# A macaron transformer on one core: the local layers' residual taken group by group, and the order of three engines in them changed

### What does this kernel compute?

```python
x = x + 0.5 * ffn(layernorm(x))              # 1
x = x + distance_attention(layernorm(x))     # 2
x = x + 0.5 * ffn(layernorm(x))              # 3
x = x + 0.5 * local(layernorm(x))            # 4
x = x + causal_attention(x)                  # 5, normalises by itself
x = x + 0.5 * local(layernorm(x))            # 6

def local(x):                                # two layers, 8 heads of 64, window 64
    for l in range(2):
        h = shift_token(x)                   # second half of the row from the token before
        q, k, v = split(h @ wqkv[l])
        q, k = l2norm(q) * qs, l2norm(k) * ks
        q, k = rotary_xpos(q, k)
        x = x + softmax(band(q @ k.T)) @ v @ wo[l]      # this and the previous window
        h = layernorm(shift_token(x)) @ w1[l] + b1[l]
        a, g = split(h)
        x = x + (a * gelu(g)) @ w2[l] + b2[l]
    return x
```

### Which lines change?

Five things change. In the local stages the X addition of a group (`finish`) runs on VectorE at r = 1 of the step in which the group's second layer ends; in the first local stage it also takes that group's moments, in the second the sync engine stores that group's 256 KB to the output. The log and exponential of the norms of the tile of r = 2 move from r = 3 to the end of r = 2, ahead of the Gelu table load. The order of some jobs changes: `weighted` and `attention_out` at r = 0 come first, as at r = 3; the group's turns (`t1`, `columns`) go behind the turns of the probabilities; GpSimd floors before it adds the rotation; VectorE reduces the norms before the rotation's products. In the causal stage the mask tile is converted on ScalarE, and PE waits for it after the first products. The moments for the second local stage have a block of their own. Semaphore declarations, the two small buffers of the new moments and the changed signature are left out here.

```diff
@@ -82,6 +82,19 @@
                 if twice:
                     act.wait_ge(rstd_ready, 3)
                     act.activation(c.deviation[:], c.second[:], ACT.Sqrt, bias=c.eps[:]).then_inc(deviation_ready, 1)
+        clear()
+
+
+def row_moments(nc, c):
+
+    with ExitStack() as st:
+        sem, clear = semaphores(nc, st, first=200)
+        stats_ready = sem("stats_ready")
+        moments_ready = sem("moments_ready")
+        with nc.Block() as block:
+            @block.vector
+            def _(dve):
+                tile_moments(dve, c, range(NT), stats_ready, moments_ready, 0)
         clear()
 
 
@@ -928,10 +948,19 @@
                     sp.dma_start(v_mix[64:P, a.j, :], v[0:64, a.j, :]).then_inc(v_mixed[a.j], 16)
                     sp.dma_start(v_mix[0:64, (a.j + 1) % G, :], v[64:P, a.j, :]).then_inc(v_mixed[a.j], 16)
 
+                def store(a):
+                    first = a.g - GROUPS
+                    sp.wait_ge(x_ready, first + 1)
+                    sp.sem_inc(rows_seen, 1)
+                    sp.dma_start(out_d.rearrange("(t p) d -> p t d", p=P)[:, bass.ds(first * G, G), :],
+                                 c.X[:, bass.ds(first * G, G), :]).then_inc(stored, 16)
+
                 def ticks(step, depth):
                     for r in range(G):
                         if mixing := tile(step, r, 1, depth):
                             mix_values(mixing)
+                        if r == 2 and out_d is not None and (ended := group(step, DOWN, depth)) and ended.depth:
+                            store(ended)
                         if r == 0 and (ahead := group(step, -1, depth)):
                             load_hs(ahead)
                         if r == 3 and (behind := group(step, 1, depth)):
@@ -940,6 +969,8 @@
                 sp.wait_ge(cleared, 1)
                 load_hs(group(0, 0, None))
                 over_steps(sp, ticks)
+                if out_d is not None:
+                    sp.wait_ge(stored, 16 * GROUPS)
 
             @block.gpsimd
             def _(pool):
@@ -1021,8 +1052,8 @@
                         if r == 1 and (ffn := group(step, FFN, depth)):
                             deviations(ffn)
                         if own := tile(step, r, 0, depth):
+                            floor_norms(own)
                             rotated(own)
-                            floor_norms(own)
 
                 pool.memset(edge[:], 0.0)
                 for b in range(B):
@@ -1161,11 +1192,11 @@
                         own, turned, out = tile(step, r, 0, depth), tile(step, r, PT, depth), tile(step, r, OT, depth)
                         scored, last = tile(step, r, TQ, depth), tile(step, r, 1, depth)
                         ffn, ending = group(step, FFN, depth), group(step, DOWN, depth)
-                        if r == 3 and out:
+                        if r in (0, 3) and out:
                             weighted(out, last)
                         if own:
                             qk(own, ffn if r == 3 else None)
-                        if r < 3 and out:
+                        if r in (1, 2) and out:
                             weighted(out, last)
                         if scored:
                             tq(scored)
@@ -1183,14 +1214,14 @@
                             project(out)
                         if scored:
                             scores(scored)
+                        if r == 2 and ffn:
+                            t3(ffn, out)
+                        if turned:
+                            pt(turned, ffn if r == 3 else None)
                         if r == 3 and (ahead := group(step, -1, depth)):
                             if out:
                                 pe.wait_ge(h1_ready, out.t + 1)
                             t1(ahead)
-                        if r == 2 and ffn:
-                            t3(ffn, out)
-                        if turned:
-                            pt(turned, ffn if r == 3 else None)
                         if r == 0 and ending:
                             down(ending, out)
                         if r == 2 and ffn:
@@ -1280,13 +1311,13 @@
                         if r == 3 and ffn:
                             gates(ffn, 0)
                             gates(ffn, 1)
-                        if r == 3 and out:
+                        if r in (0, 3) and out:
                             attention_out(out)
                         if own:
                             squares(own)
-                        if r < 3 and out:
+                        if r in (1, 2) and out:
                             attention_out(out)
-                        if last := tile(step, r, 1, depth):
+                        if r != 3 and (last := tile(step, r, 1, depth)):
                             inverse_norms(last)
                         if scored:
                             heads(scored)
@@ -1295,8 +1326,6 @@
                             act.preload_act_table_set("natural_log_exp_and_others")
                         if own:
                             values(own)
-                        if r == 3 and (ahead := group(step, -1, depth)):
-                            columns(ahead)
                         if r == 2 and ffn:
                             centred(ffn)
                             t3(ffn)
@@ -1304,8 +1333,12 @@
                             normalised(later)
                         if turned:
                             turned_out(turned)
+                        if r == 3 and (ahead := group(step, -1, depth)):
+                            columns(ahead)
                         if scored:
                             exp(scored)
+                        if r == 2 and own:
+                            inverse_norms(own)
                         if r == 2 and ffn:
                             act.preload_act_table(ACT.Gelu)
 
@@ -1328,15 +1361,15 @@
                     cos4 = cosine[:].rearrange("p (a h d) -> p a h d", a=2, d=D)
                     sin4 = sine[:].rearrange("p (a h d) -> p a h d", a=2, d=D)
                     dve.wait_ge(sq_ready, a.t + 1)
+                    if known(a.t, 2):
+                        dve.wait_ge(floor_ready, 3 * a.t - 3)
+                    dve.tensor_reduce(norm2[:, a.j % 2, :], sq[:].rearrange("p (h d) -> p h d", d=D), AX.X, ALU.add)\
+                       .then_inc(norm2_ready, 1)
                     if known(a.t, 1):
                         dve.wait_ge(rot_ready, a.t)
                     dve.tensor_tensor(cos4, qk, table(0, 0, D), ALU.mult).then_inc(turn_ready, 1)
                     dve.tensor_tensor(sin4[:, :, :, 0:32], qk[:, :, :, 32:64], table(1, 0, 32), ALU.mult).then_inc(turn_ready, 1)
                     dve.tensor_tensor(sin4[:, :, :, 32:64], qk[:, :, :, 0:32], table(1, 32, 64), ALU.mult).then_inc(turn_ready, 1)
-                    if known(a.t, 2):
-                        dve.wait_ge(floor_ready, 3 * a.t - 3)
-                    dve.tensor_reduce(norm2[:, a.j % 2, :], sq[:].rearrange("p (h d) -> p h d", d=D), AX.X, ALU.add)\
-                       .then_inc(norm2_ready, 1)
 
                 def tops(a):
                     scores = bank_qs[:].rearrange("p a (h k) -> p (a h) k", k=P)
@@ -1375,6 +1408,24 @@
                     rows = H[:, bass.ds(row(a.g), G), :]
                     dve.wait_ge(down_ready, a.g + 1)
                     dve.tensor_tensor(rows, bank_ty.rearrange("p (g e) -> p g e", e=P), rows, ALU.add).then_inc(out_ready, 1)
+
+                def finish(a):
+                    first = a.g - GROUPS
+                    rows = H[:, bass.ds(row(a.g), G), :]
+                    xs = c.X[:, bass.ds(first * G, G), :]
+                    dve.wait_ge(out_ready, a.g + 1)
+                    dve.scalar_tensor_tensor(xs, rows, 0.5, xs, ALU.mult, ALU.add).then_inc(x_ready, 1)
+                    if out_d is None:
+                        dve.wait_ge(x_ready, first + 1)
+                        dve.sem_inc(x_stats_seen, 1)
+                        for j in range(G):
+                            dve.bn_stats(x_stats[:, j, :], c.X[:, bass.ds(first * G + j, 1), :].rearrange(flat)).then_inc(x_stats_ready, 1)
+                        dve.wait_ge(x_stats_ready, G * first + G)
+                        dve.sem_inc(x_stats_seen, 1)
+                        for j in range(G):
+                            dve.bn_aggr(x_means[:, j, :], x_stats[:, j, :]).then_inc(x_means_ready, 1)
+                        dve.wait_ge(x_means_ready, G * first + G)
+                        dve.tensor_copy(c.moments[:, bass.ds(first * G, G), :], x_means[:]).then_inc(x_moments_ready, 1)
 
                 def ticks(step, depth):
                     for r in range(G):
@@ -1397,14 +1448,11 @@
                             out(ending)
                         if r == 0 and ffn:
                             row_moments(ffn)
+                        if r == 1 and (ending := group(step, DOWN, depth)) and ending.depth:
+                            finish(ending)
 
```

(39 more changed lines are left out.)

### Where does the old version spend its time?

One profiled execution on the slowest core, in us unless ns is written; L12 is line 12 of the kernel. 1 busy time (PEld: TensorE's weight loads), 2 busy tenths in 40 slices (PEclk: granted clock), 3 DMA queues, 4 the chain that ended last, 5 costly groups with the idle time before them and its releaser, 6 DMA issues. The chain is left out here.

```text
span 3556.3 us, 74663 instructions
## 1 busy us (share of the span) xinstructions
PE 3178.3 (89%) x26564; PEld 1944.6 (55%) x26564; DVE 1968.0 (55%) x4010; ACT 2314.3 (65%) x3920; POOL 1442.1 (41%) x1765
## 2 busy tenths in 40 slices
PE   7899999869999999659999999999997889999995
PEld 5322222636666666436666666666664565666663
DVE  4200000457777777355555556555565677777773
ACT  2799999347777777535555555555554577777773
POOL 1100000166666666323333333333332666666662
PEclk9899999989999999879999999999999899999998
DMA  1222221111111111000000000000000111111111
GB/s 32 34 39 39 35 39 25 65 31 37 35 34 37 37 36 30 16 12 7 6 9 6 9 6 9 6 7 8 6 9 4 36 34 34 37 36 35 35 32 34
DMA packets 121534, 90.39 MB, mean 25 GB/s; under 512 B 79872, under 2 KB 98944, under 8 KB 121216
## 3 DMA queue, kind: packets, MB, share of 16 engines
q1 hardware_dynamic: 121056, 87.70, 11.4%
q10 hardware_dynamic: 288, 0.13, 0.0%
HBM read 17.52 MB, written 2.10 MB: 6 GB/s over the span
## 5 line engine op out<-in xcount | busy, mean ns | idle before, releaser
L1857 POOL TENSOR_SCALAR e<-e,inv 128x768 f32<-128x768 f32 (+7 forms) x512 | 376.7, 748 | 758.8 <-DVE inv L1749 758.8
L1820 ACT ACTIVATE e<-e,nmax 128x768 f32<-128x768 f32 (+7 forms) x512 | 395.4, 772 | 428.5 <-DVE e L1744 425.9
L1744 DVE TENSOR_SCALAR_CACHE_REDUCE e<-slot 128x768 f32<-128x768 f32 (+7 forms) x512 | 376.2, 754 | 242.4 <-PE slot L1633 242.4
L648 ACT ACTIVATE e<-slot 128x1024 f32<-128x1024 f32 x512 | 472.5, 1087 | 11.8 <-PE slot L584 11.7
L976 POOL TENSOR_TENSOR prob<-prob,inv_total 128x1024 f32<-128x1024 f32 x128 | 242.9, 1898 | 341.5 <-DVE inv_total L1353 341.5
L1737 DVE COPY eT<-slot 128x512 f32<-128x512 f32 (+3 forms) x384 | 238.8, 622 | 233.1 <-PE slot L1644 233.0
L1644 PE MATMUL slot<-ident,e 128*128 128x128 f32 x2304 | 332.7, 280 | 8.5 <-DVE eT L1737 3.5
L1627 PE MATMUL slot<-key,q 64*128 64x512 f32 (+3 forms) x1536 | 317.2, 517 | 19.1 <-ACT v L1807 12.7
L1002 POOL TENSOR_TENSOR rot<-cosine,sine 128x1024 f32<-128x1024 f32 x128 | 302.3, 2362 | 40.2 <-DVE sine L1335 39.8
L1644 PEld LDWEIGHTS slot<-ident,e 128*128 128x128 f32 x2304 | 252.9, 141 | 92.0 <-issue 68.4
L599 PE MATMUL slot<-e,v 128*32 128x512 f32 x2048 | 277.7, 615 | 0.4 <-ACT e L648 0.4
(11 more groups left out here) (169 smaller groups left out, 6309.1 us busy)
## 6 DMA issues: line engine op xcount, KB each, us to landing
v_mix<-v SPq DMA_DIRECT2D x256, 128.0 KB, 2.3
w_qkv<-in_causal_w_dram SPq DMA_DIRECT2D x32, 192.0 KB, 2.4
query<-q_hi SPq DMA_DIRECT2D x128, 32.0 KB
keys<-q_hi SPq DMA_DIRECT2D x128, 32.0 KB
query<-q_lo SPq DMA_DIRECT2D x128, 32.0 KB
keys<-q_lo SPq DMA_DIRECT2D x128, 32.0 KB
hs<-H SPq DMA_DIRECT2D x32, 128.0 KB
h1s<-H SPq DMA_DIRECT2D x32, 128.0 KB
```

The costliest lines, as they stand in the source:

```text
L648: act.activation(e[n % E_RING][:], c.slots[n % RING][:].rearrange(flat), ACT.Exp, scale=2 * SCALE).then_inc(e_ready, 1)
L1744: dve.tensor_scalar(e[n % RING][h][:, 0:cols], c.slots[h][:].rearrange(flat)[:, 0:cols], -1.0, None, ALU.mult, ALU.min, accum_out=nmax[:, ...
L1820: act.activation(part, part, ACT.Exp, bias=nmax[:, n, h:h + 1], scale=-1.0, accum_out=total[:, n, h:h + 1]).then_inc(e_ready, 1)
L1857: pool.tensor_scalar(part, part, inv[:, n, h:h + 1], 1.0, ALU.mult, ALU.mult).then_inc(scaled, 1)
```

### How long did it take before?

| | before |
|---|---|
| median of 3 runs | 3562.2 us |
| the profiled execution, its own time | 3558.11 us |
| its span | 3556.3 us |
| PE / DVE / ACT / POOL busy over the span | 89% / 55% / 65% / 41% |
| granted TensorE clock, mean | 0.971 |
| one group of the second local stage, 3026.97 to 3072.72 us | 45.75 us |
| PE / DVE / ACT / POOL busy in it | 42.20 / 33.82 / 33.52 / 30.52 us |
| table loads of ScalarE from 2900 to 3400 us (11 groups) | 55, of 1.28 us each |
| PE at r = 3 behind the query product: L1069, L1147, L1062, L1123, L1079, L1085, by the chain's durations | 1.02 + 1.88 + 0.86 + 0.89 + 0.43 + 1.03 us |
| X additions at the end of a stage, L1407 | 4.63 us |
| moments ahead of the causal stage, L45 and L48 | 6.28 + 2.20 us |

### What happened to the run time?

The edit saved 1.5% of the run time.

| | before | after |
|---|---|---|
| median | 3560.69 us (4 runs) | 3506.61 us (4 runs, 3502.79 to 3509.28) |
| ratio | | 0.985, 95% interval 0.9833 to 0.9867 |
| profiled execution, its own time | 3558.11 us | 3507.85 us |
| its span | 3556.3 us | 3506.0 us |
| ACT busy over the span | 2314.3 us | 2200.7 us |

The account below looks back on a forecast made before the run. PE, busy 42.20 of 45.75 us a group, was to absorb most of ScalarE's removed work. 54 + 11 + 9.5 - 10 - 1.5 = 63 us, 66 with filling and draining: 3496 us, range 3450 to 3532.

Parts of the forecast that it names:

- The mechanism that it put first: Local stages: three table loads of 1.28 us a group leave the chain of waits; PE's own queue takes back most.
- The strongest way to no gain: Log and exponential each load a table at their new place: 82 us back on the chain, about 3578 us.
- a net of 0.85 us a group: Tick r = 3: probability turns start 2.0 us earlier, PE waits about 1.1 us for their copy; net gain 0.85 us.
- 0.85 us a group to flooring before the rotation and reducing the norms first: Tick r = 2: ScalarE's 1.13 us and VectorE's 0.77 us waits go; PE reaches the FFN's turns about 0.85 us sooner.
- The forecast's 54 us for all groups: Local stages: the gains at r = 3 and r = 2, together 1.7 us a group, over 32 groups.
- The ends: Last stage end: smaller X addition and store, 11 us less; ahead of the causal stage 11 us less, minus 1.5.
- the separate moments block: Moments for the second local stage in their own block: costs some 2 us more.
- filling and draining: Filling and draining were to add a little, taking the summed gain from 63 to 66 us.
- about 2.2 us of VectorE work, of which 1.1 us fits a wait: 10 us more: First local stage: eight groups get this added VectorE work in the stream, costing 10 us in all.
- the causal mask saves under 1: Causal stage: the changed handling of the mask saves less than 1 us.

### Why the forecast held, and where its terms missed

The change made the kernel 54 us faster (3560.7 to 3506.6 us); the forecast was 66 us, 3496 us, within its range of 3450 to 3532 us. The mechanism that it put first was right. That the sum came so near is in part luck: the moments in the stream and the filling cost 10 and 7 us more than forecast, and the causal mask gave about 7 us that were not forecast.

The main cause is the move of the log and exponential from between the Gelus to the tick before. With that part alone undone the kernel takes 3561.7 us, so it is worth 55 us, all of the gain; the other parts, without it, cancel to about zero. Three table loads of 1.28 us left the chain in each group of four tiles. Of their 3.85 us only 1.9 counted. The forecast said that only a part would: PE has work of its own between the query product and the probability turns. That work ends 5.8 us behind the product, and with the loads the turns started after 8.0. The Trainium skill, page "ScalarE: Activation LUTs", section "Table sets: the hidden batching unit", counts one load for a log and an exponential in one set; at their new place the trace agrees, with no load of their own, behind one that had brought the set in the last tick of the step before. At the old place, between the Gelus, it does not: there the trace showed two, one ahead of each, and the measurement decides. The strongest way to no gain, two loads at the new place, did not happen.

For the last tick of a step (r = 3) the forecast put a net of 0.85 us a group, with 1.1 us lost because PE waits for the copy of the turned probabilities. That wait is there, 1.03 us. What the forecast did not draw is that the old order has no such wait once the loads are gone, as PE makes the next query product during that copy: with the weighted values behind the query product and the group's turns ahead of those of the probabilities again, and all the rest of the change kept, the kernel takes 3478.6 us, 28 us less. The new order is a loss of 0.8 us a group (43.58 for 42.77 us).

For the tick before it (r = 2) the forecast gave 0.85 us a group to flooring before the rotation and reducing the norms first. Undone alone it costs 1.55 us a group and 23 us in all. Both waits (0.77 us of VectorE for the rotation, 1.13 us of ScalarE for the floor) went away as said. What the term left out is that it hangs together with the move of the logarithm: at the end of r = 2 the logarithm needs that tile's own floor, and with the floor behind GpSimd's rotation of 2.36 us it starts 1.52 us later behind the softmax totals (10.14 for 8.62 us), and the Gelu load with it.

The forecast's 54 us for all groups is then 16.5 + 27.2 us measured where no moments are taken in the stream, and 11.3 us in the other seven intervals when the moments are taken out: 55 us. The ends were right, too: 10.8 us at the last one (forecast 11), 9.3 ahead of the causal stage (forecast 9.5), 2 us for the separate moments block. A few us were expected from filling and draining; filling the stages cost 4.1 us instead. While the pipeline fills, VectorE's reduction of the norms (1.22 us) stands ahead of the products that free the query product's bank: PE waits 3.05 and 3.81 us for them before the second and third query products, where it waited 1.94 and 1.86. After these longer waits its clock was lower as well: from 740 to 760 us the mean granted clock was 0.67 of full speed, for 0.86 before, and the two products ran at or near 1.2 GHz (3.65 and 3.78 us, where the kernel before took 2.57 and 1.98). With only the norms and the floor put back the first stage fills 2.5 us sooner; with only the order of the turns and the weighted values put back it is 2.4 us.

Apart from these sizes, two steps failed. The first is the forecast's "about 2.2 us of VectorE work, of which 1.1 us fits a wait: 10 us more", for the eight groups that are added to X and give their moments in the first local stage. The seven intervals from the ninth group on are 20.3 us longer than without the moments. The sum of 2.2 us is what the four operations take undisturbed (0.69 + 0.87 + 0.38 + 0.17 us). But the copy of a group's moments, 128 x 8, takes 0.17 us only alone; beside GpSimd's rotation it takes 1.45 to 1.58 us and ends within 0.04 us of it. With that copy moved behind the softmax totals, the kernel takes 3493.5 us, 13 us less: two thirds of the loss hung on its place. With the moments out of the stream it takes 3491.3 us. Taking them in the stream saves about 5.4 us at the stage's end and costs 20.3. The kernel with both the old order and the moments out of the stream was not run.

The second is "the causal mask saves under 1". The conversion that ran on VectorE took 9.08 us beside GpSimd's addition of 8.81 us, both started within 0.02 us, and PE waited for it; on ScalarE it takes 0.61 us. The causal stage's first exponential comes 7.2 us sooner. PE's wait for the mask also moved behind its first products, but in the changed kernel the mask is ready at 1536.10 us, 0.4 us after the first product starts, so that move is worth 0.4 us at most. The causal stream itself is then 3.5 us longer: in its first 15 us the granted clock, a mean over stretches at 1.2 and at 2.4 GHz, was 0.80 of full speed after the change and 0.89 before, in the next 15 us 0.97 and 1.00. By an estimate from these shares that is (0.09 + 0.03) x 15 = 1.8 us; the cause of the rest stays open.

The Trainium skill, page "SBUF — State Buffer", section "Who interferes with whom", says that VectorE's copies and conversions can enter two-port modes, in which VectorE and GpSimd shut each other out and the later one waits until the other is through; that a VectorE operation with two inputs in SBUF contends with a GpSimd operation that reads SBUF; and that one with a single input outside those modes does not contend. The copy, the conversion and the `scalar_tensor_tensor` that replaced the copy (1.43 to 1.56 us) agree with it, and so does `bn_aggr`, with one input, which ran beside the rotation at its usual 0.38 us for four. One operation does not: the X addition, a `scalar_tensor_tensor` with two inputs in SBUF, took its usual 0.68 us beside GpSimd's power of 128 x 4, which reads SBUF. GpSimd's rows are rough, so how long that one reads is open, but by the measurement the addition was not held.

### What carries over to other kernels?

Where a table load stands between two uses of another table, look first for a place where the wanted table is loaded anyway; then count how much of the removed time the next engine's own queue takes back, and draw the old order again without the load before changing the order too. Before a small VectorE operation goes into a busy stream, look at what GpSimd does at that moment: its price can be the rest of GpSimd's instruction, and not its own length. A stretch that the change touches is worth a row of the profile before the forecast, even where its operation is tiny.

### What did the runs show of the hardware that was not expected?

- A VectorE copy of 128 x 8 took 0.17 us alone and up to 1.58 us beside a GpSimd `tensor_tensor` of 2.36 us, and ended within 0.04 us of it. In the kernel with norms and floor behind the rotation, the copy started 1.37 us behind the rotation's start instead of 0.81, took 1.01 us, and ended within 0.03 us of it again. A conversion of 128 x 512 took 9.08 us beside one of 8.81 us.
- VectorE's `scalar_tensor_tensor` of 128 x 512 with two inputs in SBUF took its usual 0.68 us (from 1225.61 us) beside GpSimd's power of 128 x 4 (1225.47 to 1226.51 us), so not everything that GpSimd's row covers holds it.
- Moving a held copy by one operation gave more than the time that it was held (2.45 us a group for a copy that shrank from 1.57 to 0.46 us); why was not isolated.
